# Expert steps: a stacked third chunk of the down product, three staging buffers, the turn of the activations inside the gate products, weight conversions spread over three steps

**Profiler page.** The page is one execution under the profiler, slowest core; times in us unless marked ns, Lnnn a source line. Parts: engine busy times, 40 slices in busy tenths (PEclk is TensorE's granted clock), DMA queues, the critical chain, the costliest instruction groups (busy, mean ns, idle before and its releaser), DMA issues. The chain is left out here.

```text
span 1369.7 us, 27656 instructions
## 1 busy us (share of the span) xinstructions
PE 1028.3 (75%) x6293; PEld 823.2 (60%) x6294; DVE 853.7 (62%) x1729; ACT 674.5 (49%) x1229; POOL 507.1 (37%) x521
## 2 busy tenths in 40 slices
PE   5999892358888886760599998989998999988000
PEld 5988882323434444550588886878887787776000
DVE  6999993758888875664534635353645555451754
ACT  3766667737877773220534635354645545452000
POOL 3776672114444442765121211112211112110776
PEclk9999996569999996555699999999999999989555
DMA  2004004330000001111744526254554555433676
GB/s 64 32 6 149 2 1 154 123 123 1 1 0 0 0 1 39 47 47 57 218 134 135 191 94 203 79 188 134 173 164 151 183 163 179 148 126 111 187 229 205
DMA packets 104277, 145.21 MB, mean 106 GB/s; under 512 B 12096, under 2 KB 61248, under 8 KB 103584
## 3 DMA queue, kind: packets, MB, share of 16 engines
q1 hardware_dynamic: 79056, 85.55, 19.1%
q0 software_dynamic: 13648, 38.06, 9.7%
q10 hardware_dynamic: 11520, 20.98, 4.1%
HBM read 110.70 MB, written 33.85 MB: 106 GB/s over the span
## 5 line engine op out<-in xcount | busy, mean ns | idle before, releaser
L1416 POOL COPY e_index<-s_list 128x1 uint32 x81 | 26.4, 325 | 416.1 <-PE ps_rows_T L1440 409.0
L1561 DVE TENSOR_TENSOR e_rows_T_low<-ps_rows_T,e_rows_T_high 128x512 fp32r<-128x512 f32 x81 | 55.7, 688 | 142.2 <-ACT e_rows_T_high L1511 141.7
L803 POOL TENSOR_TENSOR hidden_ln<-hidden,s_ln 128x512 f32<-128x512 f32 x64 | 90.1, 1409 | 143.0 <-DVE hidden L851 143.0
L1534 ACT ACTIVATE e_out<-ps_e_out 128x512 f32<-128x512 f32 x80 | 47.5, 593 | 153.7 <-PE ps_e_out L1449 153.7
L1556 DVE TENSOR_TENSOR e_gate_up_low<-e_stage_gate_up,e_gate_up_high (+1 forms) x64 | 61.1, 954 | 96.5 <-ACT e_gate_up_high L1505 96.5
L1419 POOL DMA_INDIRECT e_rows<-rows,e_index x81 | 86.9, 1073 | 71.3 <-POOL e_index L1416 71.3
L1447 PE MATMUL ps_e_gate<-e_gate_up_high,e_rows_T_high 128*128 x320 | 111.0, 347 | 0.0
L1447 PE MATMUL ps_e_out<-e_down_high,e_hidden_T_high 128*128 (+1 forms) x240 | 104.5, 435 | 6.9 <-DVE e_hidden_T_low L1569 4.4
L1448 PE MATMUL ps_e_gate<-e_gate_up_low,e_rows_T_high 128*128 x320 | 103.7, 324 | 0.0
L1449 PE MATMUL ps_e_gate<-e_gate_up_high,e_rows_T_low 128*128 x320 | 103.5, 324 | 0.0
L1447 PE MATMUL ps_e_up<-e_gate_up_high,e_rows_T_high 128*128 x320 | 100.8, 315 | 0.0
(11 more groups left out here) (234 smaller groups left out, 3168.1 us busy)
## 6 DMA issues: line engine op xcount, KB each, us to landing
results<-e_out ACTq DMA_DIRECT2D x80, 256.0 KB, 2.0
e_stage_gate_up<-in_L_ffn_Wg SPq DMA_DIRECT2D x32, 384.0 KB, 4.7
e_stage_gate_up<-in_L_ffn_Wu SPq DMA_DIRECT2D x32, 384.0 KB, 5.5
e_stage_down<-in_L_ffn_Wd SPq DMA_DIRECT2D x32, 256.0 KB, 3.0
s_x<-in_L_ffn_w_gate SPq DMA_DIRECT2D x1, 4096.0 KB, 16.9
weight_stage<-in_L_ffn_w_up SPq DMA_DIRECT2D x1, 4096.0 KB, 13.6
s_x<-in_L_ffn_w_down SPq DMA_DIRECT2D x1, 4096.0 KB, 13.9
rows<-r_mixed SPq DMA_DIRECT2D x16, 256.0 KB, 2.0
```

The costliest lines, as they stand in the source:

```text
L803: nc.gpsimd.tensor_tensor(hp[:, par, n * 512:(n + 1) * 512], h[:, n % 2, :], S["ln"][:, n * 512:(n + 1) * 512], ALU.mult).then_inc(hp_done, 1)
L1561: nc.vector.tensor_tensor(xl[:, par, :], ps_x[:], xh[:, par, :].bitcast(F32), ALU.subtract).then_inc(xl_done, 1)
```

**Starting point.**

| what | before |
|---|---|
| device time, median of 3 runs | 1370.57 us (1370.53 to 1371.84) |
| the profiled execution: its time, its span | 1371.37 us, 1369.7 us |
| PE, DVE, ACT, POOL busy, whole span | 1028.3, 853.7, 674.5, 507.1 us |
| mean granted TensorE clock, whole span | 0.864 |
| steps of the expert stage (tiles) | 80 |
| turn of the second tile's rows, last down product of the loop starts | 662.1, 1255.0 us |
| experts' stage from there, 600 us (660 to 1260): PE busy | 558.1 us |
| DMA in the whole span | 145.21 MB, mean 106 GB/s |

**Computes.**

```python
HIDDEN, NUM_EXPERTS, TOP_K, MOE_INTER, GROUP, CHUNK_INTER, SMALL_SCALE = 512, 32, 4, 192, 2, 128, 0.05

def _moe(x2d, Wg, Wu, Wd, cw):
    g = jnp.einsum('th,ehi->eti', x2d, Wg)
    u = jnp.einsum('th,ehi->eti', x2d, Wu)
    a = jax.nn.silu(g) * u * cw.T[:, :, None]
    return jnp.einsum('eti,eih->th', a, Wd)
...
large = _moe(x, Wg, Wu, Wd, cw_large)          # 32 experts, 192 inner channels
small = _moe(x, cWg, cWu, cWd, cw_small)       # 16 experts (one for each pair), 128 inner channels
return (large + SMALL_SCALE * small).reshape(B, S, H)
```

**Change tried.**

- The third chunk of the down product (64 inner channels) becomes 128 rows deep. The activations of those 64 channels are written twice side by side, so that their turned form fills 128 partitions; VectorE replaces the lower copy by its low part. The 64 weight rows are also loaded twice. Two matmuls (with the high and the low part of the weights) take the place of three of 64 rows. They add the product lo\*lo to what was computed before.
- The small expert's channels come first, the expert's own 192 after them, and the factor 0.05 moves from the activations into the conversion of the small down weights.
- There are three staging buffers for the experts' own weights. Gate and up weights have semaphores of their own, and down weights theirs.
- The turn of the activations (three transposes) moves from before the gate products to their middle.
- Conversions come after the silu (ScalarE) and after the activations' product (VectorE); the up weights are converted one step later than the gate weights, the down weights two steps later.

```diff
@@ -1262,6 +1262,7 @@
             return ctx.enter_context(nc.semaphore(name))
 
         SLOTS = 3
+        STAGES = 3
...
         d_hi = sb("e_down_high", [P, SLOTS, 3, C], F32R)
         d_lo = sb("e_down_low", [P, SLOTS, 3, C], F32R)
-        st_gu = sb("e_stage_gate_up", [P, 2, 2, CT, LARGE], F32)
-        st_d = sb("e_stage_down", [P, 2, 2, C], F32)
+        st_gu = sb("e_stage_gate_up", [P, STAGES, 2, CT, LARGE], F32)
+        st_d = sb("e_stage_down", [P, STAGES, 2, C], F32)
         st_sgu = sb("e_stage_small_gate_up", [P, 2, 2, CT, SMALL], F32)
...
         sg = sb("e_silu", [P, 2, WIDE], F32)
-        a = sb("e_hidden", [P, 2, WIDE], F32)
+        a = sb("e_hidden", [P, 2, 3 * P], F32)
         ah = sb("e_hidden_T_high", [P, 2, 3 * P], F32R)
-        al = sb("e_hidden_T_low", [P, 2, 3 * P], F32R)
+        al = sb("e_hidden_T_low", [P, 2, 2 * P], F32R)
         y = sb("e_out", [P, 2, C], F32)
         ps_x = ps("ps_rows_T", [P, 512], F32)
...
 
-        large_in = [sem(f"e_large_in{i}") for i in range(2)]
-        small_in = [sem(f"e_small_in{i}") for i in range(2)]
-        staged = sem("e_staged")
+        gate_up_in = [sem(f"e_gate_up_in{i}") for i in range(STAGES)]
+        down_in = [sem(f"e_down_in{i}") for i in range(STAGES)]
+        small_gate_up_in = [sem(f"e_small_gate_up_in{i}") for i in range(2)]
+        small_down_in = [sem(f"e_small_down_in{i}") for i in range(2)]
+        gate_up_staged = sem("e_gate_up_staged")
+        down_staged = sem("e_down_staged")
...
 
+        def scales(part):
+
+            return (1.0, 1.0) if part < DOWN else (SMALL_SCALE, 1.0, 1.0)
+
         def pieces(e, part):
 
-            st, slot, sst = e % 2, e % SLOTS, (e // 2) % 2
+            st, slot, sst = e % STAGES, e % SLOTS, (e // 2) % 2
             if part < DOWN:
-                for stage, i, lo, hi in ((st_gu, st, 0, LARGE), (st_sgu, sst, LARGE, WIDE)):
+                for stage, i, lo, hi in ((st_gu, st, SMALL, WIDE), (st_sgu, sst, 0, SMALL)):
                     yield (stage[:, bass.ds(i, 1), part, :, :].rearrange("p a k n -> p (a k) n"),
                            gu_hi[:, bass.ds(slot, 1), part, :, lo:hi].rearrange("p a k n -> p (a k) n"),
                            gu_lo[:, bass.ds(slot, 1), part, :, lo:hi].rearrange("p a k n -> p (a k) n"))
             else:
-                for n, stage, k in ((P, st_d[:, bass.ds(st, 1), 0, :], 0), (P, st_sd[:, bass.ds(sst, 1), :], 1),
-                                    (REST, st_d[0:REST, bass.ds(st, 1), 1, :], 2)):
-                    yield stage, d_hi[0:n, bass.ds(slot, 1), k, :], d_lo[0:n, bass.ds(slot, 1), k, :]
+                for stage, k in ((st_sd[:, bass.ds(sst, 1), :], 0), (st_d[:, bass.ds(st, 1), 0, :], 1),
+                                 (st_d[:, bass.ds(st, 1), 1, :], 2)):
+                    yield stage, d_hi[:, bass.ds(slot, 1), k, :], d_lo[:, bass.ds(slot, 1), k, :]
 
         block = ctx.enter_context(nc.Block())
...
             def rows(ap, i):
-                return ap[bass.ds(i, 1), :, :].rearrange("a (k p) n -> p (a k) n", p=P)
-
-            def load(e, st, pair, sst, before):
-
-
-                sp.wait_ge(up_low, done(e - 1))
-                if st == 0:
+                return ap[i].rearrange("(k p) n -> p k n", p=P)
+
+            def load_gate_up(e):
+                st, pair = e % STAGES, e // 2
+                if e >= STAGES:
+                    sp.wait_ge(up_low, done(e - STAGES + 1))
+                if e % 2 == 0:
                     for n, name in enumerate(("L1_ffn_cWg", "L1_ffn_cWu")):
-                        sp.dma_start(st_sgu[:, sst, n, :, :], rows(A[name], pair)).then_inc(small_in[sst], 16)
+                        sp.dma_start(st_sgu[:, pair % 2, n, :, :], rows(A[name], pair)).then_inc(small_gate_up_in[pair % 2], 16)
                 for n, name in enumerate(("L1_ffn_Wg", "L1_ffn_Wu")):
-                    sp.dma_start(st_gu[:, st, n, :, :], rows(A[name], e)).then_inc(large_in[st], 16)
-                if before:
...
-            load(0, 0, 0, 0, None)
-            for n in range(1, 4):
+
+            def load_down(e):
+                st, pair = e % STAGES, e // 2
+                if e >= STAGES:
+                    sp.wait_ge(d_low, done(e - STAGES + 1))
+                if e % 2 == 0:
+                    sp.dma_start(st_sd[:, pair % 2, :], A["L1_ffn_cWd"][pair]).then_inc(small_down_in[pair % 2], 16)
+                sp.dma_start(st_d[:, st, 0, :], A["L1_ffn_Wd"][e, 0:P, :]).then_inc(down_in[st], 16)
+                for half in range(2):
+                    sp.dma_start(st_d[half * REST:half * REST + REST, st, 1, :], A["L1_ffn_Wd"][e, P:LARGE, :]).then_inc(down_in[st], 16)
+
+            def gate_up_landed(e):
+                sp.wait_ge(gate_up_in[e % STAGES], 32 * (e // STAGES + 1))
+                sp.wait_ge(small_gate_up_in[e // 2 % 2], 32 * (e // 4 + 1))
+                sp.sem_inc(gate_up_staged, 1)
+
+            def down_landed(e):
+                sp.wait_ge(down_in[e % STAGES], 48 * (e // STAGES + 1))
+                sp.wait_ge(small_down_in[e // 2 % 2], 16 * (e // 4 + 1))
+                sp.sem_inc(down_staged, 1)
+
+            for e in range(E):
+                load_gate_up(e)
+                if e:
+                    gate_up_landed(e - 1)
+                load_down(e)
+                if e:
+                    down_landed(e - 1)
+            gate_up_landed(E - 1)
...
                 last.then_inc(turned, 1)
 
-            def products(out, lhs_hi, lhs_lo, rhs_hi, rhs_lo, parts):
-
-                for k, n in enumerate(parts):
+            def products(out, lhs_hi, lhs_lo, rhs_hi, rhs_lo, parts, stacked=None, between=None):
+
+                for k in range(parts):
+                    if between is not None and k == parts // 2:
+                        between()
                     at = slice(k * P, (k + 1) * P)
-                    nc.tensor.matmul(out, lhs_hi[0:n, at], rhs_hi(k, n), start=(k == 0), stop=False)
-                    nc.tensor.matmul(out, lhs_hi[0:n, at], rhs_lo(k, n), start=False, stop=False)
-                    last = nc.tensor.matmul(out, lhs_lo[0:n, at], rhs_hi(k, n), start=False, stop=(k == len(parts) - 1))
+                    nc.tensor.matmul(out, lhs_hi[:, at], rhs_hi(k), start=(k == 0), stop=False)
+                    nc.tensor.matmul(out, lhs_hi[:, at], rhs_lo(k), start=False, stop=False)
+                    last = nc.tensor.matmul(out, lhs_lo[:, at], rhs_hi(k), start=False, stop=(k == parts - 1 and stacked is None))
+                if stacked is not None:
+                    nc.tensor.matmul(out, stacked, rhs_hi(parts), start=False, stop=False)
+                    last = nc.tensor.matmul(out, stacked, rhs_lo(parts), start=False, stop=True)
...
+
+                def turn_hidden():
+                    pe.wait_ge(a_done, done(t))
+                    pe.wait_ge(al_done, done(t - 1))
+                    for k in range(3):
+                        last = nc.tensor.transpose(ps_a[:, k * P:(k + 1) * P], a[:, 1 - par, k * P:(k + 1) * P], S["ident"][:])
+                    last.then_inc(a_turned, 1)
+
                 if nxt:
                     turn(t + 1, 1 - par, tt + par)
-                if prev:
-                    pe.wait_ge(a_done, done(t))
-                    pe.wait_ge(al_done, done(t - 1))
-                    nc.tensor.transpose(ps_a[:, 0:P], a[:, 1 - par, 0:P], S["ident"][:])
-                    nc.tensor.transpose(ps_a[:, P:2 * P], a[:, 1 - par, LARGE:WIDE], S["ident"][:])
-                    nc.tensor.transpose(ps_a[0:REST, 2 * P:3 * P], a[:, 1 - par, P:LARGE], S["ident"][:]).then_inc(a_turned, 1)
+                if prev and not mid:
+                    turn_hidden()
                 if mid:
                     pe.wait_ge(gate_low, done(e + 1))
                     pe.wait_ge(xl_done, done(t + 1))
                     pe.wait_ge(silu_done, done(t - 1))
                     products(ps_g[par][:], xh[:, par, :], xl[:, par, :], gate_up(gu_hi, slot, 0), gate_up(gu_lo, slot, 0),
-                             [P] * CT).then_inc(gate_done, 1)
+                             CT, between=turn_hidden if prev else None).then_inc(gate_done, 1)
+                if mid:
                     pe.wait_ge(up_low, done(e + 1))
                     pe.wait_ge(a_done, done(t - 1))
...
                     products(ps_y[1 - par][:], ah[:, 1 - par, :], al[:, 1 - par, :], down(d_hi, slot_prev), down(d_lo, slot_prev),
-                             [P, P, REST]).then_inc(down_done, 1)
+                             2, stacked=ah[:, 1 - par, 2 * P:3 * P]).then_inc(down_done, 1)
...
             def prepare_high(e, part, t):
-                act.wait_ge(staged, e + 1)
+                act.wait_ge(down_staged if part == DOWN else gate_up_staged, e + 1)
 
                 act.wait_ge(down_done if part == DOWN else up_done, done(t))
-                for src, hi, lo in pieces(e, part):
-                    last = nc.scalar.activation(hi, src, ACT.Copy)
```

(73 more changed lines are left out.)

**Predicted.** TensorE was taken to set the pace in the expert stage, with 56 us lost in disturbed steps. 1370.6 - 32 (pace) - 35 (disturbed steps) = 1303 us, 8 times in 10 between 1287 and 1329 us.

**Outcome.** Change in run time: -3.2%.

The kernel takes 1326.95 us (median of 4 runs, 1326.37 to 1327.30) against 1370.55 us before on the same chip; the ratio is 0.9683, 95% interval 0.9667 to 0.9698. That is 43.6 us less, inside the range of the prediction and 24 us above its centre.

The account below looks back on a forecast made before the run.

Parts of the forecast that it names:

- Step 1: Expert-stage pace: two 128-row matmuls replace three of 64, gaining 0.45 us a step; the activations' turn loses 0.05 us.
- Step 2: Expert stage, pace carried into time: a step of 6.3 us gains 0.4 x 80 = 32 us, every step counted.
- Step 3: Expert stage's disturbed steps: separate weight waits, a third buffer and silu ahead of conversions bring back 35 of 56 us.
- keep room: VectorE and ScalarE, busy about 35 of 60 us, were said to have time to spare.
- The slower side: One-tile experts: late conversions make 20 more steps wait 5.1 us each; 140 us lost, about 1445 us; chance slower 0.03.

**Why the total came out in the range, and which reasons were not right.**

**Main cause.** The measured gain of 43.6 us (1370.6 to 1327.0) rests on the new staging of the weights, with three buffers and separate signals: put into the kernel before by itself, it took 45.4 us off (1370.2 to 1324.8 us). It is worth as much beside the shorter steps: the stacked chunk alone took 1356.7 us, chunk, turn and new staging together 1309.7 us, 47 us less (the turn's place is worth nothing measurable in the changed kernel: 1324.1 us with it put back). Separate signals for gate and up weights and for down weights, with the loads written out, gave 20.5 us, and the third buffer on top of them the other 25 us. Together they end seven steps of 11 to 14 us, in which ScalarE waited for weights with the silu behind it. TensorE then waited for the activations, and after the wait it was granted half the clock (0.50 in the 6 us around one such step, 0.94 on the mean of 60 us with one, 1.00 without), so that the 1.85 us from the first gate product to the first up product became 2.99 to 3.35 us. The time over the pace of undisturbed steps fell from 57.1 to 13.7 us. The other parts of the change cancel: with the stacked chunk and the turn added to the staging the kernel takes 1309.7 us, 15 us less, and moving the conversions puts it back to 1327.0 us, 17 us more.

**Step 1, the pace: right in kind, too small.** The prediction gave the stacked chunk 0.45 us a step and charged 0.05 us for the turn, 32 us in all. The part from the first down product to the next turn fell by 0.51 us, from 2.36 to 1.85 us. From the turn of rows to the first up product it is 2.52 us instead of 2.58; that too comes with the chunk, since the kernel with the chunk alone and the one with the turn put back have 2.52 us as well. So the turn's new place cost and gave nothing. An undisturbed step is 6.15 us instead of 6.71, which in 78 steps is 43.7 us. Three matmuls of 64 rows had cost 0.97 us, more than three of 128 rows (0.70 us): the first and the second began 0.09 to 0.10 us late, and so did the turn of rows behind them. Where the depth changes, the weights are loaded only as the matmul begins (timeline of the weight loads before; the matmul to the second one began at 1241.56):

```profile
1241.00 0.19 PEld L1449 LDWEIGHTS ps_e_out<-e_down_high,e_hidden_T_low 128*128 128x128 f32 x1
1241.55 0.18 PEld L1447 LDWEIGHTS ps_e_out<-e_down_high,e_hidden_T_high 64*128 64x128 f32 x1 [0.36 <-issue]
```

That is 0.55 us behind the load before it, where others follow 0.23 us apart. The Trainium skill, in "TensorE: Matmul & The Clock Gate", section "Step-by-step: what each phase is for", says that a weight load is pulled ahead of running matmuls if the row groups do not conflict or if it goes to the background weight buffer. The trace shows loads pulled ahead by some 0.2 us, but that rule does not tell the cases here apart: a load of 128 rows behind one of 128 uses the same rows and came early, a load of 64 behind one of 128 did not. Why a change of depth stops it is open.

**Step 2, where the pace arrives: the term that was missing.** The prediction took every step to gain in full. But the stacked chunk alone brought 12.5 us (1369.2 to 1356.7), and added to the new staging, with the turn, 15 us. Two things took the rest. Without the staging, faster steps waited longer for the same weights (ScalarE 50.4 us instead of 43.4 us). And TensorE's sequencer has a lag. After the last low part of the turned activations is written, it has to issue the down products, read two expert numbers into registers and take the branches before the next turn can start: 3.24 us where the second of its two loops closes (2.97 to 3.03 us in the first, which holds no `If`), 2.87 us where only an `If` lies between two steps, and 2.6 us where neither does. The low part is ready 3.3 us into a step before and 3.5 us into one after. With the lag the next turn can start 6.55, 6.2 or 5.9 us into a step before, which a step of 6.71 us hides, and 6.75, 6.4 or 6.1 us into one after, of which a step of 6.15 us hides only the last. That took 23.2 us ahead of the turns in the changed kernel (2.7 us before). With only the two reads moved behind the turn it became 0.6 us, and the time fell by some 15 us (1327.0 to 1311.5 us); part of the gain was lost to waits ahead of the down products (24.9 to 30.3 us). How the rest of the lag divides among issuing, branches and fetching instructions is not shown. The Trainium skill gives a floor of about 600 ns for a `tensor_load`, in "DMA: Bandwidth & Descriptors", section "Latency and other measured facts"; if a read of an expert number is one, which no run here shows, two of them would be an estimated 1.2 us of the lag. The runs bound the cost of the two reads only from below: taking them out of the way cut the lag by at least 0.6 us.

**Step 3, 35 of 56 us back in the disturbed steps: the step that failed.** In the changed kernel nothing came back net (57.1 us over the pace before, 58.4 us after). The prediction named three reasons. Separate signals and the third buffer were right, and larger than forecast: they alone took 43.4 us of it away. It held the rest to be lost because experts of one tile need weights faster than they land; with the new staging alone only 13.7 us were left, and ScalarE waited 0.9 us for gate and up weights, so that limit did not show. "The silu comes ahead of the conversions" was wrong: with the conversions put back, the silu behind the gate weights' again, the kernel was 17 us faster (1309.7 us). Behind the silu, all the conversions of a one-tile step run into ScalarE's copy of the results and thus into the turned activations; the waits ahead of the down products were 24.9 us, against 14.2 us with the conversions back. And the faster steps themselves brought 27.8 us of waits, 15.5 of them ahead of the turns, where the sequencer's lag of step 2 stands. The remark that VectorE and ScalarE "keep room" at 35 of 60 us rested on a mean; the room was in other steps.

**The slower side.** The prediction feared that conversions put off would come too late in 20 more steps. Waits did come, but mostly in pieces of 0.5 to 2.3 us ahead of the down products; one step alone was long (11.75 us).

**The sum.** The centre was 24 us too low, and the measured steps account for it: staging gave 45.4 us where 35 were forecast, chunk and turn gave 15.1 us in time where 32 were, and the conversions cost 17.2 us where nothing was charged. These make 43.3 us, against 67. The size of the total was right in part by luck: too little for the staging made up for some of what the other two terms had too high, and only the width of the range (up to 1329) took in the rest.

**What to carry to other kernels.**

When steps of a pipeline wait for staged data, see what each signal really covers: a conversion that waits for a later load which it does not read can cost about as much as a missing buffer (here 20.5 us with the loads written out, against 25). Before a step is made shorter, list what else bounds it and at what length, the sequencer's own work at its head among it (here up to 3.24 us from the last signal waited for to the next step), and move register reads behind the first work that does not need them. Work put off to clear one path has to be placed in the free time of its engine in the fullest step, not in the mean one.

**What the runs showed of the hardware beyond what was expected.**

- The lag of TensorE's sequencer goes by the control flow between two steps and varies little otherwise. Where it held up the turn, in the changed kernel and in those with the chunk alone, the turn back or the conversions back, it was mostly 2.6 us (2.3 to 2.7) with neither loop nor `If` between the steps, 2.82 to 2.88 us at an `If`, 2.97 to 3.03 us at the edge of the first loop, which has no `If`, and 3.20 to 3.26 us at the edge of the second, which has one, but for a few steps. In the profile it stands only as "issue".
- A matmul of 64 rows after ones of 128 is no cheaper for its depth. The three took 0.97 us to the next step, two of 128 rows 0.46 us; the third followed the second at 0.23 us, as matmuls of 128 rows do, and each change of depth cost some 0.1 to 0.2 us.
- The same kernel part gave 43.7 us in pace and 12.5 us in time: a saving on the busiest engine counts only in the steps that it alone sets.
